# A lookup tower: cold-table gathers that add into one sum per tile in the DMA, instead of gathers into slots and a sum on VectorE

**Profiler page.** How to read it: one execution, slowest core, us unless ns; L and a number is a source line. 1 busy time by engine, 2 the same in 40 slices (tenths; PEclk the granted TensorE clock), 3 DMA queues, 4 the chain that set the end, 5 groups by cost and what they waited for, 6 DMA issues and landing times.

```text
span 528.3 us, 3892 instructions
## 1 busy us (share of the span) xinstructions
PE 388.8 (74%) x1204; PEld 230.9 (44%) x1204; DVE 290.8 (55%) x344; ACT 208.2 (39%) x169; POOL 362.8 (69%) x308
## 2 busy tenths in 40 slices
PE   1777864777679999990389999931999900099998
PEld 0555642556446566650246676511344300044432
DVE  4687765589979998870447797601233401113320
ACT  2677665588467565550146655310200200010022
POOL 6888787888888878877777887777777777500000
PEclk9899988799789999996599999975999965589999
DMA  4877879755444455411444451111111111100000
GB/s 131 185 208 240 237 204 223 200 164 148 121 119 128 128 137 138 120 27 25 93 96 116 119 123 23 27 25 27 26 27 26 26 27 25 22 1 0 0 0 1
DMA packets 33745, 49.03 MB, mean 93 GB/s; under 512 B 9769, under 2 KB 11305, under 8 KB 33665
## 3 DMA queue, kind: packets, MB, share of 16 engines
q1 hardware_dynamic: 24002, 38.86, 27.3%
q0 software_dynamic: 9728, 9.98, 9.8%
HBM read 48.51 MB, written 0.17 MB: 92 GB/s over the span
## 4 chain that ended last, share of the span: by engine, by line
POOL 66%; issue 18%; PE 12%; DMA 3%; DVE 1%; POOLq 0%; SPq 0%; ACT 0%; DVEq 0%
POOL gathered L288 66%; PE z_ps L687 5%; PE z_ps L654 3%; DMA late<-in_ids_hot 1%; DMA index<-in_ids 1%; PE rot_ps L625 1%; PE z_ps L646 1%; PE rot_ps L646 1%; PE acc_ps L662 1%; DMA gathered<-in_tbl,index 0%; DVE cold_sum L451 0%; PE acc_ps L612 0%; DMA ids_rows<-ids_h 0%; POOLq L65 0%; PE z_ps L633 0%
## 5 line engine op out<-in xcount | busy, mean ns | idle before, releaser
L288 POOL DMA_INDIRECT gathered<-in_tbl,index x304 | 362.5, 1193 | 95.5 <-issue 95.2
L590 PE MATMUL acc_ps<-onehot,halves 125*128 125x512 f32 x672 | 178.7, 421 | 54.1 <-ACT onehot L322 42.8
L322 ACT ACTIVATE onehot<-narrow 125x2048 fp32r<-125x2048 bf16 x84 | 157.4, 1908 | 56.9 <-DVE narrow L438 55.0
L590 PEld LDWEIGHTS acc_ps<-onehot,halves 125*128 125x128 f32 x672 | 133.3, 203 | 99.2 <-ACT onehot L322 47.7
L438 DVE TENSOR_SCALAR onehot<-ids_bc,row_sb 125x2048 fp32r<-125x2048 f16 x84 | 109.0, 1297 | 35.8 <-PE acc_ps L590 26.7
L687 PE MATMUL z_ps<-prod,wa 128*128 128x512 f32 x256 | 120.4, 592 | 0.0
L451 DVE TENSOR_REDUCE cold_sum<-gathered 128x64 f32<-128x1216 f32 x16 | 35.5, 2243 | 85.2 <-DMA gathered<-in_tbl,index 85.1
L518 DVE TENSOR_TENSOR prod<-rot_ps,s_rep 128x512 f32<-128x512 f32 x68 | 46.1, 686 | 56.2 <-PE rot_ps L625 56.1
L687 PEld LDWEIGHTS z_ps<-prod,wa 128*128 128x128 f32 x256 | 48.2, 189 | 46.7 <-issue 41.8
L612 PE MATMUL acc_ps<-eye_sb,cold_sum 128*64 128x128 f32 x32 | 7.0, 390 | 80.3 <-DVE cold_sum L451 80.3
L438 DVE TENSOR_SCALAR narrow<-ids_bc,row_sb 125x2048 bf16<-125x2048 f16 x84 | 62.2, 741 | 0.0
(11 more groups left out here) (39 smaller groups left out, 91.5 us busy)
## 6 DMA issues: line engine op xcount, KB each, us to landing
ids_bc<-ids_rows SPq DMA_DIRECT2D x39, 512.0 KB, 5.8
stage<-in_tbl SPq DMA_DIRECT2D x32, 250.0 KB
gathered<-in_tbl,index POOLq DMA_INDIRECT x304, 3.1
stage<-in_tbl SPq DMA_DIRECT2D x8, 312.5 KB
wa<-in_pair_a SPq DMA_DIRECT2D x8, 256.0 KB, 5.9
late<-in_pair_b SPq DMA_DIRECT2D x8, 256.0 KB, 7.5
w_sb<-in_W_top SPq DMA_DIRECT2D x2, 512.0 KB, 10.6
late<-in_ids_hot SPq DMA_DIRECT2D x1, 512.0 KB, 5.7
```

What stands on the lines that cost most here:

```text
L288: nc.gpsimd.indirect_dma_start(out=gathered[:, u, g, :], out_offset=None, in_=tables[f], in_offset=bass.IndirectOffsetOnAxis(ap=index[:, u ...
L322: nc.scalar.activation(onehot[0:ROWS_P, (before + g) % SLOTS, :], narrow[0:ROWS_P, (before + g) // 2 % NARROW, :], ACT.Copy)\
L590: last = nc.tensor.matmul(acc_ps[:, s * PASS_CHUNKS + a, :], halves[0:ROWS_P, v % QUAD, g * TWO + i, :], onehot[0:ROWS_P, (before + g) % S ...
```

**Timings so far.**

| what | value |
|---|---|
| time, median of 3 runs (lowest to highest) | 528.34 us (528.05 to 530.09) |
| span of the profiled execution, whose own time this is | 528.3 us |
| GpSimd (POOL) busy | 362.8 us, 69% |
| VectorE (DVE) busy | 290.8 us, 55% |
| TensorE (PE) busy | 388.8 us, 74% |
| indirect gathers on GpSimd | 304, mean 1193 ns |
| idle time of GpSimd just before them | 95.5 us in all |
| VectorE reduces of gathered rows | 16, mean 2243 ns, 35.5 us in all |
| bytes that the gathers moved | 9.98 MB in 9728 packets, 9.8% of 16 engines' span |

**Reference program.**

```python
e = jnp.stack([tbl_0[ids[:, 0]], tbl_1[ids[:, 1]], ..., tbl_38[ids[:, 38]]], axis=1)
# _L0_rec_ref, B = 2048, E = 64:
f_sigma = jnp.sum(inputs, axis=1)
p = (f_sigma[:, :, None] * f_sigma[:, None, :]).reshape(B, E * E)
z = p @ p_weight                                   # 4096 x 256
h = jnp.concatenate([z, dense_ctx], axis=1)
h = jnp.maximum(h @ W_top1 + b_top1, 0.0)          # 272 x 512
h = jnp.maximum(h @ W_top2 + b_top2, 0.0)          # 512 x 256
y = h @ W_top3                                     # 256 x 1
```

**Modification.** All indices are loaded ahead, four tiles at a time, and `index` has a place for each of the 16 tiles. The gathers of a tile write straight into `cold_sum`: that of the first cold table overwrites, the other 18 add to what is there (`compute_op=ALU.add`). An adding gather waits until the one before it of the same tile has landed. Gathers are issued round four tiles in turn: table 0 for tiles 0 to 3, table 1 for tiles 0 to 3, and so on. The loop of two turns is written out. The reduces on VectorE, the buffer `gathered` and the counting of free slots go; TensorE waits for the gathers themselves.

```diff
--- before.py
+++ after.py
@@ -15,7 +15,6 @@
 CHUNK_TILES = 4
 CHUNKS = TILES // CHUNK_TILES
 CB = CHUNK_TILES * P
-GATHER_SLOTS = 8
 ROWS_P = 125
 
 
@@ -73,8 +71,7 @@
             return ctx.enter_context(nc.semaphore(name))
 
 
-        index = sb("index", [P, GATHER_SLOTS, FIELDS], i32)
-        gathered = sb("gathered", [P, GATHER_SLOTS, COLD, EMB], fp32)
+        index = sb("index", [P, TILES, FIELDS], i32)
         cold_sum = sb("cold_sum", [P, TILES, EMB], fp32)
         ids_raw = sb("ids_raw", [P, FLAT], i32)
         ids_h = sb("ids_h", [P, TWO, FLAT], fp16)
@@ -121,7 +118,7 @@
         z_ps = ps("z_ps", [P, 2, CB])
 
 
-        index_landed = [sem(f"index_landed{i}") for i in range(GATHER_SLOTS)]
+        index_landed = [sem(f"index_landed{i}") for i in range(CHUNKS)]
         first_landed = sem("first_landed")
         ids_landed = sem("ids_landed")
         ids_cast = sem("ids_cast")
@@ -133,9 +130,7 @@
         pair_w_landed = sem("pair_w_landed")
         dense_landed = sem("dense_landed")
         weight_landed = sem("weight_landed")
-        tile_landed = [sem(f"tile_landed{i}") for i in range(GATHER_SLOTS)]
-        tiles_begun = sem("tiles_begun")
-        slot_free = sem("slot_free")
+        tile_landed = [sem(f"tile_landed{t}") for t in range(TILES)]
         high_ready = sem("high_ready")
         low_ready = sem("low_ready")
         direct_ready = sem("direct_ready")
@@ -206,15 +201,13 @@
                                      [[0, P], [N_HOT * BATCH, TWO], [1, WIDTH]]))\
                     .then_inc(ids_bc_landed[n % 2], 16)
 
-            def next_indices(begin, end):
-
-                for t in range(begin, end):
-                    sp.wait_ge(tile_landed[t % GATHER_SLOTS], t // GATHER_SLOTS * 16 * COLD)
-                    sp.dma_start(index[:, t % GATHER_SLOTS, :], ids_tiles[:, t, :])\
-                        .then_inc(index_landed[t % GATHER_SLOTS], 16)
-
-            sp.dma_start(index[:, 0, :], ids_tiles[:, 0, :]).then_inc(index_landed[0], 16)
+            def load_indices(c):
+                tiles = slice(c * CHUNK_TILES, (c + 1) * CHUNK_TILES)
+                sp.dma_start(index[:, tiles, :], ids_tiles[:, tiles, :]).then_inc(index_landed[c], 16)
+
+            load_indices(0)
             load_table(0)
+            load_indices(1)
 
             sp.dma_start(ids_first[:, :], bass.AP(ids_hot.tensor, 0, [[0, P], [1, WIDTH]])).then_inc(first_landed, 16)
             sp.dma_start(row_sb[:, :], row_of).then_inc(row_landed, 16)
@@ -226,8 +219,8 @@
                 .then_inc(ids_stored, 16)
             sp.wait_ge(ids_stored, 16)
             load_ids(1)
-            for u in range(1, GATHER_SLOTS):
-                sp.dma_start(index[:, u, :], ids_tiles[:, u, :]).then_inc(index_landed[u], 16)
+            for c in range(PASS_CHUNKS, CHUNKS):
+                load_indices(c)
             for v in range(2, VISITS):
 
                 sp.wait_ge(low_ready, v - 1)
@@ -260,17 +253,12 @@
                         sp.dma_start(w3_sb[:, :], w3.rearrange("(k p) o -> p (k o)", p=P)).then_inc(weight_landed, 16)
                         sp.dma_start(b1_sb[:, :], b1.rearrange("(k p) -> p k", p=P)).then_inc(weight_landed, 16)
                         sp.dma_start(b2_sb[:, :], b2.rearrange("(k p) -> p k", p=P)).then_inc(weight_landed, 16)
-                if v == N_HOT:
-                    next_indices(GATHER_SLOTS, GATHER_SLOTS + CHUNK_TILES)
                 if v == FIRST_MAIN:
 
                     sp.wait_ge(w1d_ready, 2)
                     for i in range(4):
                         sp.dma_start(w1d_four[i * DENSE:(i + 1) * DENSE, :], w1d_parts[:, i % 2, :].bitcast(fp32))\
                             .then_inc(w1d_placed, 16)
-                if v == SECOND_MAIN:
-                    next_indices(GATHER_SLOTS + CHUNK_TILES, TILES)
-
 
             sp.wait_ge(y_copied, CHUNKS)
             sp.dma_start(out.rearrange("b o -> o b"), y_sb[:, :]).then_inc(out_landed, 16)
@@ -278,17 +266,22 @@
 
         @block.gpsimd
         def _(pool):
-            with pool.Fori(0, TILES // GATHER_SLOTS) as turn:
-                for u in range(GATHER_SLOTS):
-                    pool.wait_ge(index_landed[u], (turn + 1) * 16)
-
-                    pool.wait_ge(slot_free, turn * GATHER_SLOTS + u + 1)
-                    pool.sem_inc(tiles_begun, 1)
-                    for g, f in enumerate(cold):
-                        nc.gpsimd.indirect_dma_start(
-                            out=gathered[:, u, g, :], out_offset=None, in_=tables[f],
-                            in_offset=bass.IndirectOffsetOnAxis(ap=index[:, u, f:f + 1], axis=0),
-                        ).then_inc(tile_landed[u], 16)
+            def gather(t, g):
+
+                f = cold[g]
+                if g:
+                    pool.wait_ge(tile_landed[t], 16 * g)
+                nc.gpsimd.indirect_dma_start(
+                    out=cold_sum[:, t, :], out_offset=None, in_=tables[f],
+                    in_offset=bass.IndirectOffsetOnAxis(ap=index[:, t, f:f + 1], axis=0),
+                    compute_op=ALU.add if g else ALU.bypass,
+                ).then_inc(tile_landed[t], 16)
+
+            for c in range(CHUNKS):
+                pool.wait_ge(index_landed[c], 16)
+                for g in range(COLD):
+                    for u in range(CHUNK_TILES):
+                        gather(c * CHUNK_TILES + u, g)
 
         def rows_of(v, j):
 
@@ -405,8 +398,6 @@
         @block.vector
         def _(dve):
 
-            dve.sem_inc(slot_free, GATHER_SLOTS)
-
             dve.wait_ge(first_landed, 16)
             nc.vector.tensor_copy(ids_bc[:, 0, 0:WIDTH], ids_first[:, :])
             nc.vector.tensor_scalar(ids_bc[:, 0, WIDTH:TWO * WIDTH], ids_first[:, :], 1.0, None, ALU.subtract)\
@@ -443,13 +434,6 @@
 
             def build_visit(v):
                 build(0, v, groups_before(v), J[v % N_HOT], behind(v))
-
-            def sum_tile(t):
-                slot = t % GATHER_SLOTS
-
-                dve.wait_ge(tile_landed[slot], (t // GATHER_SLOTS + 1) * 16 * COLD)
-                nc.vector.tensor_reduce(cold_sum[:, t, :], gathered[:, slot, :, :].rearrange("p g e -> p e g"),
-                                        AX.X, ALU.add).then_inc(slot_free, 1)
 
             def split_dense_weights():
 
@@ -468,9 +452,6 @@
                 build_visit(v)
                 if v == N_HOT - 3:
                     split_dense_weights()
-                if v >= N_HOT - 2:
-                    for u in range(2):
-                        sum_tile((v - N_HOT) % 2 * 2 + u)
 
             def pair_weights(k):
 
@@ -530,10 +511,6 @@
                     nc.vector.tensor_tensor(prod_last[EMB:P, :], last[EMB:P, :], prod_last[EMB:P, :].bitcast(fp32),
                                             ALU.subtract).then_inc(last_high, 1)
 
-            def sums(c):
-                for u in range(CHUNK_TILES):
-                    sum_tile(c * CHUNK_TILES + u)
-
 
             build_visit(N_HOT)
 
@@ -550,7 +527,6 @@
             dve.wait_ge(w1d_placed, 16 * 4)
             nc.vector.tensor_copy(w1d_sb[:, :], w1d_four[:, :]).then_inc(w1d_copied, 1)
             build_visit(SECOND_MAIN - 1)
-            sums(1)
             build_visit(SECOND_MAIN)
             sum_parts(1)
             for v in range(SECOND_MAIN, VISITS):
@@ -562,7 +538,6 @@
                 product(1, k)
 
             for c in range(PASS_CHUNKS, CHUNKS):
-                sums(c)
                 sum_parts(c)
                 for k in range(STEPS):
                     product(c, k)
@@ -607,7 +582,8 @@
 
             def add_cold(c):
 
-                pe.wait_ge(slot_free, GATHER_SLOTS + (c + 1) * CHUNK_TILES)
+                for u in range(CHUNK_TILES):
+                    pe.wait_ge(tile_landed[c * CHUNK_TILES + u], 16 * COLD)
                 for u in range(CHUNK_TILES):
                     last = nc.tensor.matmul(acc_ps[0:EMB, c, u * P:(u + 1) * P], cold_sum[:, c * CHUNK_TILES + u, :],
                                             eye_sb[:, :], start=False, stop=u == CHUNK_TILES - 1, skip_group_check=True)
```

More of the change, by code:

```diff
@@ L55, in tower @@
     ACT = mybir.ActivationFunctionType
-    AX = mybir.AxisListType
     FIELDS = len(tables)
```

**Forecast.** GpSimd's gathers and the issue gaps between them were taken to bound the kernel. The sum was 528.3 - 2.2 (last reduce gone) + 1 (later first gather) + 2 (waits for landings) = 529 us, with a range of 523 to 562 us.

**After the run.** The edit cost 28.5% of the run time.

The changed kernel took 683.67 us (median of 4 runs, 676.25 to 688.94) against 529.22 us for the kernel before on the same chip (528.05 to 530.29). The ratio is 1.285, with a 95% interval of 1.276 to 1.294: slower by some 154 us. The profiled execution took 684.89 us, with a span of 682.9 us.

A forecast was written before the change was run, and what follows sets the result against it.

The forecast's parts named there:

- The pace of a gather: On GpSimd: an undisturbed gather keeps 0.94 us of descriptor writing and 0.30 us of gap, 1.25 us each, for 304 gathers.
- this danger: On GpSimd: an adding gather costs more descriptor writing; 288 at 0.1 us more each make 29 us, 557 us in all.
- The transfers: DMA landings of adding gathers, which also read their destination: guessed at 3 to 4 us, against a plain median of 3.1 us.
- The waits for landings: GpSimd before a tile's next gather, 5.0 us after its last: met in time where DMA is quiet; 2 us allowed in all.
- The end: After the last gather: without VectorE's last reduce TensorE starts chunk 3 at about 460.0 instead of 462.25 us, 2.2 us gained.
- The start: Before the first gather on GpSimd: the first index load is four tiles rather than one, estimated at 1 us later.

**Why the prediction was wrong.**

Slower by over 0.5% was given the largest single chance, 0.45, but the time of 529 us and the range of 523 to 562 us missed 683.67 us by far.

**The pace of a gather: the step that failed.** I took an undisturbed gather at 0.94 us on GpSimd and a gap of 0.30 us, and kept that pace for gathers that add. The gap stayed; the gather went to 1.54 us. This is the main cause of the outcome: 288 gathers at 0.60 us more are 172.8 us, on the engine whose work sets the end. It is shown in both directions. With the whole new structure kept and every gather overwriting, so that only the addition is gone, the kernel took 546.8 us and gathers were back at 0.94 us. With only the addition (and one filling of the buffer with zeros) put into the kernel before, with no waits between gathers, it took 680.1 us and gathers were at 1.54 us. I had named this danger, but priced it at 0.1 us each, 29 us in all, with no row under the figure. The kernel before had no adding gather, so its trace could give no price, and an error in the price of one counted 288 times. The range should have shown that.

Fewer rows hardly help: with 64 rows instead of 128 in the gathers of 18 of the 19 tables (one run), an adding gather still took about 1.42 us and an overwriting one 0.92 us. So most of the extra is in the instruction, not in the data. The page on DMA of the Trainium skill ("DMA: Bandwidth & Descriptors", section "Anatomy of one DMA — SWDGE (gpsimd) path") calls descriptor generation "small, variable". In this case the measurement decides: it was 0.94 us per gather when overwriting and 1.54 us when adding, and it set the end of the kernel.

**The transfers: about right.** I guessed that the destination's read would lengthen the time from issue to landing to 3 to 4 us. Its median was 3.1 us before and after. From the start of the last gather to the first work on its result was 2.41 us before and 3.08 us after, of which 0.60 us is the longer time on GpSimd: the transfer itself was hardly slower. What changed is the form: 41984 packets for the same 9.98 MB. It goes with the addition and not with the structure: the new structure with overwriting gathers made 9728, the kernel before with adding ones 41984. The counts fit 32 packets for an overwriting gather of 128 rows (304 x 32 = 9728) and one per row and 16 more for an adding one (16 x 32 + 288 x 144 = 41984). The run with 64 rows, in which every second of these gathers added, fits too with its 16640: 512 for the 16 full ones, 144 overwriting ones at 32, and 144 adding ones at 80. Packets alone don't set GpSimd's time: 64 packets and 64 rows fewer took off 0.12 us of 1.54 us.

**The waits for landings: mis-sized.** I allowed 2 us. In the changed kernel they were 13.7 us in 14 waits, of which 9.5 us are more than the usual gap. That it was not more is due to the slow pace itself, which puts four gathers 7.4 us apart. At the plain pace, 5.0 us apart, the new structure with overwriting gathers waited 41.8 us in 38 waits, 30.4 us net, and was 16 us slower than the kernel before. So even at no cost for adding, the change would have lost: where other transfers run beside them, the gathers that GpSimd waited for landed only some 5 to 10 us after it began them. (The longest landing there, 16.8 us, is mostly GpSimd's own work: that gather held it for 10.5 us.) The kernel before, which collects rows in slots, waited for no landing in its trace. That the waits are the whole of these 16 us is not shown: with twice the distance between a tile's gathers, for half of the tiles, they fell by 25.3 us and the time by only 5.5 us. The page on DMA of the Trainium skill ("DMA: Bandwidth & Descriptors", section "Rules for kernel authors") says why such waits can't be dropped: an accumulating transfer reads its destination and writes it later, and a write that lands in between is lost. No run here tried it without the waits on the same bytes.

**The end: right.** I said that only the last reduce lies on the path and is worth 2.2 us. From the end of the last gather on GpSimd to TensorE's start was 3.71 us before (458.54 to 462.25 us) and 1.54 us after (615.69 to 617.23 us): 2.17 us gained. VectorE's other reduces, 33 us in all, bought nothing that these runs show, as VectorE did not set the end.

**The start: wrong in sign, and small.** I expected the first gather 1 us later because four tiles of indices come in one load. It began at 3.09 us instead of 3.65 us.

**What to carry to other kernels.**

When the engine that issues DMAs sets the end, the cost of a change is the count of issues times what one issue costs that engine; an option of the transfer, here the addition, can raise it by 64% (0.94 to 1.54 us) while bytes and the median landing stay the same. Where the trace of before has no instruction of the new kind, its price has no row, and the range must be as wide as count times a plausible price. Work on an engine that waits anyway (VectorE had 21.5 us of idle time before its last reduce) is cheap to keep; moving it onto the work that sets the end, here GpSimd's gathers, was not.

**What the runs showed of the hardware.**

The transfers' share in the chain of waits misleads here: 16% in the changed kernel and 38% in the same kernel with overwriting gathers, which was 137 us faster. A gather whose wait is met late is followed back through the transfer for its full landing, though only 13.7 us of GpSimd's time was such waiting in the changed kernel.

Gathers are stretched while VectorE runs its operations with 16-bit operands back to back, and not by the reduces that the change removed. In the kernel before, the 121 gathers that overlap such a one-hot operation (a TENSOR_SCALAR on f16) took 1.56 us on average, the other 183 took 0.95 us. In the changed kernel, where 16 of the 304 overwrite, it is 2.03 us for 103 and 1.50 us for the other 201. VectorE and GpSimd in the kernel before, 129 to 134 us: two gathers run at 0.94 us while two reduces of 2.2 us each are under way.

```profile
130.93 4.48 DVE L451 TENSOR_REDUCE cold_sum<-gathered 128x64 f32<-128x1216 f32 x2
...
132.12 0.94 POOL L288 DMA_INDIRECT gathered<-in_tbl,index  x1 [0.30 <-issue]
133.37 0.94 POOL L288 DMA_INDIRECT gathered<-in_tbl,index  x1 [0.30 <-issue]
```

The longest gather of the changed kernel, 126.12 to 138.28 us, lies beside a train of VectorE's one-hot operations; some of its first and its last neighbours:

```profile
126.12 12.16 POOL L274 DMA_INDIRECT cold_sum<-in_tbl,index  x1 [0.30 <-issue]
126.16 1.27 DVE L429 TENSOR_SCALAR onehot<-ids_bc,row_sb 125x2048 fp32r<-125x2048 f16 x1
127.36 0.74 DVE L429 TENSOR_SCALAR narrow<-ids_bc,row_sb 125x2048 bf16<-125x2048 f16 x1
...
136.82 1.29 DVE L429 TENSOR_SCALAR onehot<-ids_bc,row_sb 125x2048 fp32r<-125x2048 f16 x1
138.03 0.75 DVE L429 TENSOR_SCALAR narrow<-ids_bc,row_sb 125x2048 bf16<-125x2048 f16 x1
```

That is a reading of traces, and no run isolated it by taking these operations away. The Trainium skill ("DMA: Bandwidth & Descriptors", section "SWDGE vs HWDGE vs iDMA") says that VectorE in its two-port mode locks GpSimd out of the memory where descriptors are written. These rows agree as far as they go; they do not show the mode itself. In the changed kernel fewer gathers meet these operations (103 against 121), and each is stretched less (by about 0.5 instead of 0.6 us). Why the one-hot operations stretched an adding gather less, and so why all this stretching came to 76 us before and 52 us after (the gathers' total length less 304 x 0.943 us, and less 16 x 0.943 and 288 x 1.54 us) was not settled.
